# Putting the k side ahead of the q and v side when four heads are unpacked in a delta-rule attention kernel

## The chip, the cores and the metric

One Trainium2 chip; the kernel runs on 8 cores with the same program, each core on 4 of the 32 sequences. The metric is device time in microseconds (us) of the slowest core. Engines: PE (TensorE), DVE (VectorE), ACT (ScalarE), POOL (GpSimd), SP (SyncE, DMA issue only here).

## The reference

A pre-norm layer: `x = x + attn(layernorm(x))`, then `x = x + ffn(layernorm(x))`, with D = 1024, 8 heads of 128, sequences of 2048 tokens. The change lies in the attention, of which this is the core:

```python
q = _causal_depthwise_conv_silu(hidden_states @ q_w, conv_q_w)   # k and v likewise
beta = jax.nn.sigmoid(hidden_states @ b_w)
# per head, chunks of 32 tokens:
q = _l2norm(q); k = _l2norm(k)
v = v * beta[..., None]; kb = k * beta[..., None]
attn = jnp.where(tri_strict, -(kb @ jnp.swapaxes(k, -1, -2)), 0.0)
...                                     # (I - attn)^-1 by forward substitution
u = attn @ v;  w = attn @ kb
def step(S, inp):
    qi, ki, ui, wi = inp
    attn_i = jnp.where(tri_incl, qi @ jnp.swapaxes(ki, -1, -2), 0.0)
    ui = ui - wi @ S
    oi = qi @ S + attn_i @ ui
    S = S + jnp.swapaxes(ki, -1, -2) @ ui
    return (S, oi)
...
o = g * o + (1.0 - g) * v_token         # g = sigmoid(hidden_states @ mix_w + ...)
```

`_l2norm(x)` is `x * rsqrt(sum(x*x) + 1e-12)`. The feed-forward part uses ternary weights, an exact GELU and a layernorm over 4096.

## The kernel before

Each core goes through 16 stripes of 512 columns (4 sequences x 128 tokens). In phase 1 a stripe gets its layernorm statistics, the q, k, v projections with convolution and SiLU for 8 heads (the conv loop, L453 to L501), then the delta rule, then the output projection (L839). Phase 2 (from L996 on) is the feed-forward part.

The delta rule of a stripe runs over 4 blocks of 128 columns (`c4`) and 2 groups of 4 heads (`grp`), so 128 head groups in all, and each group runs through the same stages for its 4 heads (`pks`):

1. PE transposes k, v and q of each head into PSUM (L550). Heads 0 and 2 use bank P_bA, heads 1 and 3 use P_bB; a head has 384 columns there, k at 0, v at 128, q at 256. Then PE forms k k^T and k q^T of each head in its own bank (P_fA, P_fB, P_sA, P_sB; L558, L565), and k S into P_prA and P_prB (L648 is emitted later, but waits for nothing in stage 2).
2. The loop `for pk in pks` at L571, which the change takes apart. Per head, in this order: square of k and square of q with their row sums on ACT (L573, L578); copies `ktm` and `vtm` out of PSUM on DVE (L583, L586); square roots on ACT (L589, L593); on DVE the reciprocals (L597 for k, L600 for q), then five products on 128x1 columns of `scaq` (L605 1/|k|^2, L610 times -beta, L614 beta/|k|, L617 g/|q|, L620 1-g); then `Abd`, the masked and scaled k k^T (L625), `Mt`, the masked k q^T (L631), and `Xu`, v scaled, read out of P_bA or P_bB (L637).
3. PE transposes Abd back into the k columns of P_bA and P_bB (L656), ACT copies it out as C0 (L660).
4. Three rounds of squaring (L673, evacuated by DVE at L685 and ACT at L692), `Ya` on DVE (L702), five triangular products (L713 to L735), `ubd` on ACT (L740), the outputs (L758, L766), gate and norm (L778 to L806), the update of S (L814, L818), and the transpose of the output (L824, L828).

No scheduler reorders anything: each engine executes its instructions in the order in which they are emitted. `Emitter.op` derives the waits. For tiles in `reads` and `writes` these are the usual ones. A PSUM bank named in `banks` is handled as one thing, whatever columns are touched and whether it is read or written:

```python
for b in banks:
    for oeng, (sv, og) in self.bk.get(b, {}).items():
        if oeng == engine and engine == "tensor":
            continue
        add(sv[0], sv[1], selfok=True)
```

So an instruction waits for the last instruction of every engine that named the same bank before it, of its own engine too (PE excepted). Each instruction adds one to its engine's semaphore, so a wait for one also covers all that this engine was given before it.

## Time and profile before

| | us |
|---|---|
| median of 2 runs | 10,860.8 (10,750.8 and 10,970.8) |
| the profiled execution, its own time | 10,905.1 |
| its span on the slowest core (core 0) | 10,903.6 |
| spans of the other cores | 10,735.8 to 10,896.2 |
| PE busy | 6,166.3 (57 %) |
| DVE busy | 4,872.1 (45 %) |
| ACT busy | 3,755.1 (34 %) |
| granted TensorE clock, mean of the two dies | 0.693 and 0.707 |

The span is the time from the first to the last instruction of the slowest core. Busy shares are means over stages with quite different limits, so a stage has to be read by itself: which instruction was waited for, and what then went on. The head groups lie between about 220 and 7,490 us. The granted clock is TensorE's, as a share of 2.4 GHz.

### The profile page before, as it was taken

How to read it: one execution, taken by the hardware profiler on the slowest of the kernel's cores; microseconds unless marked ns; L12 is line 12 of the kernel's file. 1: busy time of each engine (PE TensorE's matmuls, PEld its weight loads, DVE VectorE, ACT ScalarE, POOL GpSimd, SP SyncE). 2: the span in 40 equal slices, each digit the busy share in tenths (PEclk: the TensorE clock that was granted, in tenths of full speed). 3: DMA queues.
4: the chain of work that ended last, by engine and by line, in shares of the span. 5: the costliest groups of instructions: out<-in, count | busy, mean ns of one | idle time of the engine just before them, and what ended most of it. 6: DMA issues, size and time to landing. Idle time of an engine off the chain costs nothing.

```text
span 10903.6 us, 157070 instructions; the slowest of 8 cores (10735.8 to 10903.6 us)
## 1 busy us (share of the span) xinstructions
PE 6166.3 (57%) x37166; PEld 2602.6 (24%) x37590; DVE 4872.1 (45%) x15599; ACT 3755.1 (34%) x13169; POOL 307.5 (3%) x1064
## 2 busy tenths in 40 slices
PE   3444444444444444444444444452588888888888
PEld 1222222222222222222222222221132222322223
DVE  4464554545545465554645545463322222222222
ACT  1433434334343433434334343334412223132221
POOL 1000000000000000000000000000000000000000
PEclk8566665756656566575666757565778889888888
DMA  3000010100001000010000000002210110101101
GB/s 46 13 16 24 5 28 1 28 24 5 24 5 28 20 9 24 5 28 9 20 24 5 27 2 24 24 1 85 66 35 24 28 31 20 37 22 31 27 21 32
DMA packets 146801, 253.68 MB, mean 23 GB/s; under 512 B 21810, under 2 KB 54772, under 8 KB 144884
## 3 DMA queue, kind: packets, MB, share of 16 engines
q1 hardware_dynamic: 65364, 134.44, 4.3%
q0 software_dynamic: 43680, 42.04, 2.9%
q10 hardware_dynamic: 36864, 67.13, 1.6%
q8 instruction: 337, 5.52, 0.2%
q14 instruction: 556, 4.55, 0.1%
HBM read 218.40 MB, written 67.11 MB: 26 GB/s over the span
## 4 chain that ended last, share of the span: by engine, by line
PE 48%; DVE 22%; issue 12%; ACT 12%; DMA 5%; DVEq 1%; another core or an unknown queue 1%; ACTq 1%; SPq 0%; POOL 0%; POOLq 0%
ACT ubd L740 4%; PE P_prA L1026 2%; PE P_prA L1095 2%; PE P_sB L1026 2%; PE P_sA L1026 2%; PE P_prB L1095 2%; PE P_sA L1095 2%; PE P_sB L1095 2%; DVE convb L475 2%; PE P_prB L1026 2%; ACT scr_s L793 2%; DVE sl_Abd L625 2%; PE P_sB L453 2%; PE P_prB L453 2%; PE P_prA L453 1%
## 5 line engine op out<-in xcount | busy, mean ns | idle before, releaser
L1044 ACT ACTIVATE h_sb<-ysb 128x512 bf16<-128x512 f32 x512 | 322.3, 630 | 720.3 <-DVE ysb L1041 720.1
L814 PE MATMUL P_prB<-ubd,sl_ktm 128*128 128x512 bf16 x256 | 149.9, 586 | 743.1 <-DVE sl_oms L787 741.5
L787 DVE SCALAR_TENSOR_TENSOR sl_oms<-P_prA,scaq,sl_ofin 128x128 bf16<-128x128 f32 x256 | 89.8, 351 | 1043.9 <-PE P_prB L758 1030.2
L656 PE MATMUL P_bA<-ident,sl_Abd 128*128 128x128 bf16 x256 | 68.0, 265 | 818.9 <-DVE sl_ktm L583 805.7
L372 ACT ACTIVATE x2s_p<-attb 128x512 bf16<-128x512 bf16 x128 | 80.5, 629 | 1261.3 <-PE P_sA L367 1121.2
L1051 ACT ACTIVATE x2s_p<-h_sb 128x512 bf16<-128x512 bf16 x512 | 322.2, 629 | 76.5 <-PE P_prA L1026 1.3
L793 ACT ACTIVATE scr_s<-sl_oms 128x128 bf16<-128x128 bf16 x512 | 158.4, 309 | 522.7 <-DVE sl_oms L787 519.3
L802 DVE RECIPROCAL scaq<-scaq 128x1 f32<-128x1 f32 x512 | 83.6, 163 | 488.1 <-ACT scaq L798 488.1
L1026 PE MATMUL P_prA<-attb,Wfc 128*128 128x512 bf16 x992 | 278.0, 429 | 4.7 <-issue 4.0
L1095 PE MATMUL P_prA<-h_sb,Wpr 128*128 128x512 bf16 x1000 | 272.2, 435 | 2.8 <-issue 1.8
L1026 PE MATMUL P_prB<-attb,Wfc 128*128 128x512 bf16 x1000 | 261.0, 405 | 2.4 <-issue 1.3
L1026 PE MATMUL P_sB<-attb,Wfc 128*128 128x512 bf16 x1000 | 259.4, 403 | 2.5 <-issue 1.4
L495 POOL COPY tails<-convb 128x12 bf16<-128x12 bf16 x384 | 74.0, 193 | 6578.6 <-DVE convb L475 6578.6
L1026 PE MATMUL P_sA<-attb,Wfc 128*128 128x512 bf16 x992 | 257.0, 402 | 2.5 <-issue 1.5
L685 DVE CAST sl_D<-P_fA 128x128 bf16<-128x128 f32 x384 | 111.9, 291 | 298.1 <-PE P_fB L673 262.2
L1095 PE MATMUL P_sA<-h_sb,Wpr 128*128 128x512 bf16 x1000 | 243.0, 401 | 1.6
L1095 PE MATMUL P_sB<-h_sb,Wpr 128*128 128x512 bf16 x1000 | 242.9, 401 | 1.6
L1095 PE MATMUL P_prB<-h_sb,Wpr 128*128 128x512 bf16 x1008 | 243.2, 401 | 1.0
L656 PE MATMUL P_bB<-ident,sl_Abd 128*128 128x128 bf16 x256 | 67.9, 265 | 287.0 <-DVE sl_Xu L637 231.9
L550 PE MATMUL P_bA<-ident,fmk 128*128 128x128 bf16 x256 | 73.9, 289 | 274.9 <-DVE bgtm L528 254.0
L656 PEld LDWEIGHTS P_bA<-ident,sl_Abd 128*128 128x128 bf16 x256 | 26.7, 104 | 843.4 <-issue 839.7
L1041 DVE TENSOR_TENSOR ysb<-P_prA,bc_f 128x512 f32<-128x512 f32 x128 | 88.5, 692 | 297.9 <-PE P_prA L1033 285.1
(425 smaller groups left out, 17636.7 us busy)
## 6 DMA issues: line engine op xcount, KB each, us to landing
xfc<-x SPq DMA_DIRECT2D x128, 256.0 KB, 3.7
attn_s<-attnsb ACTq DMA_DIRECT2D x128, 256.0 KB, 3.5
attf<-attn_s SPq DMA_DIRECT2D x128, 256.0 KB, 3.5
y<-ysb ACTq DMA_DIRECT2D x128, 256.0 KB, 3.4
xb<-x POOLq DMA_DIRECT2D x128, 128.0 KB, 3.0
gstage<-w_fcT SPq DMA_DIRECT2D x64, 256.0 KB, 2.8
gstage<-w_prT SPq DMA_DIRECT2D x64, 256.0 KB, 2.7
qstage<-w_fcT SPq DMA_DIRECT2D x8, 2048.0 KB, 8.3
```

Of the source, the lines that this page charges most:

```text
L453: e.matmul(pb[:, 0:ST], wsb[:, a * 1024 + h * 128:a * 1024 + h * 128 + 128], xbs[:, a * ST:(a + 1) * ST], start=(a == 0), stop=False),
L475: B.op("vector", lambda e, cb=cb, pb=pb: e.tensor_tensor(bass.AP(cb, 3, [[524, 128], [131, 4], [1, 128]]), pb[:, 0:ST], bc_f[:, :], ALU.mult),
L625: e.scalar_tensor_tensor(sl["Abd"][pk["i"]][:, :], pk["pf"][:, 0:128], scaq[:, sc + 7:sc + 8], maskbd[:, :], ALU.mult, ALU.mult),
L656: B.op("tensor", lambda e, pk=pk: e.transpose(pk["pb"][:, pk["bo"]:pk["bo"] + 128], sl["Abd"][pk["i"]][:, :], ident[:, :]), reads=(f"Abd{i ...
L685: co=co: e.tensor_copy(sl[dstn][pk["i"]][:, :], pk["pf"][:, co:co + 128]),
L740: B.op("scalar", lambda e, pk=pk, i=i: e.copy(ubd[pk["i"]][32 * i:32 * i + 32, 128 * i:128 * (i + 1)], pk["pf"][32 * i:32 * i + 32, 288:416]),
L793: B.op("scalar", lambda e, pk=pk, sc=sc: e.activation(scr_s[0][:, :], sl["oms"][pk["i"]][:, :], AF.Square, accum_out=scaq[:, sc + 11:sc + ...
L814: B.op("tensor", lambda e, pk=pk, pp=pp: e.matmul(pp[:, :], sl["ktm"][pk["i"]][:, :], ubd[pk["i"]][:, :], start=True, stop=True), reads=(f ...
L1026: B.op("tensor", lambda e, a=a, j=j, pb=pb: e.matmul(pb[:, 0:ST], Wfc[:, a * HFF + j * 128:a * HFF + j * 128 + 128], attb[:, a * ST:(a + 1 ...
L1044: B.op("scalar", lambda e, j=j: e.activation(h_sb[:, j * ST:(j + 1) * ST], ysb[:, :], AF.Gelu), reads=("ysb",), writes=(f"h_{j}",))
L1051: B.op("scalar", lambda e, j=j: e.activation(x2s_p2[j % 2][:, :], h_sb[:, j * ST:(j + 1) * ST], AF.Square), reads=(f"h_{j}",), writes=(f"x ...
L1095: B.op("tensor", lambda e, j=j, dcn=dcn, pb=pb: e.matmul(pb[:, 0:ST], Wpr[:, j * D + dcn * 128:j * D + dcn * 128 + 128], h_sb[:, j * ST:(j ...
```

## The change

The loop at L571 is split into six loops over the same four heads. No instruction is added or removed and no operand changes; the order on ACT and DVE does:

1. `ktm` copy (DVE), then the square of k (ACT);
2. square root for k (ACT);
3. reciprocal for k and its three products (DVE: L597, L605, L610, L614);
4. `Abd` and `Mt` (DVE);
5. square and square root for q (ACT);
6. `vtm` copy, reciprocal for q, g/|q|, 1-g, and `Xu` (DVE).

Only the emission order in the source decides the waits, so they change with it.

```diff
--- before.py
+++ after.py
@@ -569,39 +569,27 @@
                                 start=True, stop=True, tile_position=(0, 32 * i)),
                                 reads=(pk["kfn"], pk["qfn"]), banks=(pk["bkF"],))
                     for pk in pks:
-                        i_, sc = pk["i"], pk["sc"]
+                        i_ = pk["i"]
+                        B.op("vector", lambda e, pk=pk: e.tensor_copy(
+                            sl["ktm"][pk["i"]][:, :], pk["pb"][:, pk["bo"]:pk["bo"] + 128]),
+                            banks=(pk["bkB"],), writes=(f"ktm{i_}",))
                         B.op("scalar", lambda e, pk=pk: e.activation(
                             scr_s[0][:, :], pk["pb"][:, pk["bo"]:pk["bo"] + 128],
                             AF.Square, accum_out=scaq[:, pk["sc"]:pk["sc"] + 1]),
                             banks=(pk["bkB"],),
                             writes=(f"ssk{i_}", "scr0"))
-                        B.op("scalar", lambda e, pk=pk: e.activation(
-                            scr_s[0][:, :], pk["pb"][:, pk["bo"] + 256:pk["bo"] + 384],
-                            AF.Square, accum_out=scaq[:, pk["sc"] + 1:pk["sc"] + 2]),
-                            banks=(pk["bkB"],),
-                            writes=(f"ssq{i_}", "scr0"))
-                        B.op("vector", lambda e, pk=pk: e.tensor_copy(
-                            sl["ktm"][pk["i"]][:, :], pk["pb"][:, pk["bo"]:pk["bo"] + 128]),
-                            banks=(pk["bkB"],), writes=(f"ktm{i_}",))
-                        B.op("vector", lambda e, pk=pk: e.tensor_copy(
-                            sl["vtm"][pk["i"]][:, :], pk["pb"][:, pk["bo"] + 128:pk["bo"] + 256]),
-                            banks=(pk["bkB"],), writes=(f"vtm{i_}",))
+                    for pk in pks:
+                        i_, sc = pk["i"], pk["sc"]
                         B.op("scalar", lambda e, sc=sc: e.activation(
                             scaq[:, sc + 2:sc + 3], scaq[:, sc:sc + 1],
                             AF.Sqrt, bias=1e-12),
                             reads=(f"ssk{i_}",), writes=(f"sqk{i_}",))
-                        B.op("scalar", lambda e, sc=sc: e.activation(
-                            scaq[:, sc + 3:sc + 4], scaq[:, sc + 1:sc + 2],
-                            AF.Sqrt, bias=1e-12),
-                            reads=(f"ssq{i_}",), writes=(f"sqq{i_}",))
+                    for pk in pks:
+                        i_, sc = pk["i"], pk["sc"]
+                        bcol = bgtm[:, c4 * 16 + pk["q"]:c4 * 16 + pk["q"] + 1]
                         B.op("vector", lambda e, sc=sc: e.reciprocal(
                             scaq[:, sc + 4:sc + 5], scaq[:, sc + 2:sc + 3]),
                             reads=(f"sqk{i_}",), writes=(f"rsk{i_}",))
-                        B.op("vector", lambda e, sc=sc: e.reciprocal(
-                            scaq[:, sc + 5:sc + 6], scaq[:, sc + 3:sc + 4]),
-                            reads=(f"sqq{i_}",), writes=(f"rsq{i_}",))
-                        bcol = bgtm[:, c4 * 16 + pk["q"]:c4 * 16 + pk["q"] + 1]
-                        gcol = bgtm[:, c4 * 16 + 8 + pk["q"]:c4 * 16 + 8 + pk["q"] + 1]
                         B.op("vector", lambda e, sc=sc: e.tensor_mul(
                             scaq[:, sc + 6:sc + 7], scaq[:, sc + 4:sc + 5],
                             scaq[:, sc + 4:sc + 5]),
@@ -614,13 +602,8 @@
                         B.op("vector", lambda e, sc=sc, bcol=bcol: e.tensor_mul(
                             scaq[:, sc + 8:sc + 9], scaq[:, sc + 4:sc + 5], bcol),
                             reads=(f"rsk{i_}", f"bgtm{c4}"), writes=(f"rsb{i_}",))
-                        B.op("vector", lambda e, sc=sc, gcol=gcol: e.tensor_mul(
-                            scaq[:, sc + 9:sc + 10], gcol, scaq[:, sc + 5:sc + 6]),
-                            reads=(f"rsq{i_}", f"bgtm{c4}"), writes=(f"grsq{i_}",))
-                        B.op("vector", lambda e, sc=sc, gcol=gcol: e.tensor_scalar(
-                            scaq[:, sc + 10:sc + 11], gcol, -1.0, 1.0,
-                            ALU.mult, ALU.add),
-                            reads=(f"bgtm{c4}",), writes=(f"omg{i_}",))
+                    for pk in pks:
+                        i_, sc = pk["i"], pk["sc"]
                         B.op("vector", lambda e, pk=pk, sc=sc:
                              e.scalar_tensor_tensor(
                                  sl["Abd"][pk["i"]][:, :], pk["pf"][:, 0:128],
@@ -633,6 +616,33 @@
                             masku[:, :]),
                             reads=("masku",), banks=(pk["bkF"],),
                             writes=(f"Mt{i_}",))
+                    for pk in pks:
+                        i_, sc = pk["i"], pk["sc"]
+                        B.op("scalar", lambda e, pk=pk: e.activation(
+                            scr_s[0][:, :], pk["pb"][:, pk["bo"] + 256:pk["bo"] + 384],
+                            AF.Square, accum_out=scaq[:, pk["sc"] + 1:pk["sc"] + 2]),
+                            banks=(pk["bkB"],),
+                            writes=(f"ssq{i_}", "scr0"))
+                        B.op("scalar", lambda e, sc=sc: e.activation(
+                            scaq[:, sc + 3:sc + 4], scaq[:, sc + 1:sc + 2],
+                            AF.Sqrt, bias=1e-12),
+                            reads=(f"ssq{i_}",), writes=(f"sqq{i_}",))
+                    for pk in pks:
+                        i_, sc = pk["i"], pk["sc"]
+                        gcol = bgtm[:, c4 * 16 + 8 + pk["q"]:c4 * 16 + 8 + pk["q"] + 1]
+                        B.op("vector", lambda e, pk=pk: e.tensor_copy(
+                            sl["vtm"][pk["i"]][:, :], pk["pb"][:, pk["bo"] + 128:pk["bo"] + 256]),
+                            banks=(pk["bkB"],), writes=(f"vtm{i_}",))
+                        B.op("vector", lambda e, sc=sc: e.reciprocal(
+                            scaq[:, sc + 5:sc + 6], scaq[:, sc + 3:sc + 4]),
+                            reads=(f"sqq{i_}",), writes=(f"rsq{i_}",))
+                        B.op("vector", lambda e, sc=sc, gcol=gcol: e.tensor_mul(
+                            scaq[:, sc + 9:sc + 10], gcol, scaq[:, sc + 5:sc + 6]),
+                            reads=(f"rsq{i_}", f"bgtm{c4}"), writes=(f"grsq{i_}",))
+                        B.op("vector", lambda e, sc=sc, gcol=gcol: e.tensor_scalar(
+                            scaq[:, sc + 10:sc + 11], gcol, -1.0, 1.0,
+                            ALU.mult, ALU.add),
+                            reads=(f"bgtm{c4}",), writes=(f"omg{i_}",))
                         B.op("vector", lambda e, pk=pk, sc=sc:
                              e.tensor_single_scalar(
                                  sl["Xu"][pk["i"]][:, :], pk["pb"][:, pk["bo"] + 128:pk["bo"] + 256],
```

## Rows read from the trace of the kernel before

**Rows 1.** The page: its first line, and the chain that ended last by engine.

```profile
span 10903.6 us, 157070 instructions; the slowest of 8 cores (10735.8 to 10903.6 us)
...
PE 48%; DVE 22%; issue 12%; ACT 12%; DMA 5%; DVEq 1%; another core or an unknown queue 1%; ACTq 1%; SPq 0%; POOL 0%; POOLq 0%
```

**Rows 2.** Line L625: duration min/median/max in ns, first and last start.

```profile
L625 DVE SCALAR_TENSOR_TENSOR sl_Abd<-P_fA,scaq,maskbd x128: 349/350/352, 222.2 to 7453.7; 128x128 bf16<-128x128 f32 x128
```

**Rows 3.** Who waited for whom: us in total, times, longest us.

```profile
PE P_bA L656 <- DVE sl_ktm L583: 805.7, 126, 7.5
...
PE P_bB L656 <- DVE sl_Xu L637: 231.9, 128, 2.1
```

**Rows 4.** Windows: stretch, PE, PEld, DVE, ACT, POOL busy, PEclk, DMA, GB/s.

```profile
2117.70:2123.70 6.00, 0.00 (x0) 0.00 (x0) 4.95 (x37) 2.87 (x18) 0.00 (x0) 0.50 0.00 0
```

**Rows 5.** Timeline of PE, one group: start us, us, engine, line, operation.

```profile
2116.07 0.31 PE L550 MATMUL P_bA<-ident,fmq 128*128 128x128 bf16 x1
...
2123.79 0.27 PE L656 MATMUL P_bA<-ident,sl_Abd 128*128 128x128 bf16 x1 [6.11 <-DVE sl_ktm L583]
...
2125.81 0.26 PE L656 MATMUL P_bB<-ident,sl_Abd 128*128 128x128 bf16 x1 [1.76 <-DVE sl_Xu L637]
...
2126.69 0.31 PE L673 MATMUL P_fA<-sl_Abd,sl_C 128*128 128x128 bf16 x1
```

**Rows 6.** Timeline of DVE, same group: head 0, last Xu, next copy.

```profile
2117.48 0.22 DVE L583 COPY sl_ktm<-P_bA 128x128 bf16<-128x128 bf16 x1 [2.72 <-PE P_prA L648]
2117.80 0.23 DVE L586 COPY sl_vtm<-P_bA 128x128 bf16<-128x128 bf16 x1
2117.94 0.15 DVE L597 RECIPROCAL scaq<-scaq 128x1 f32<-128x1 f32 x1
2118.01 0.15 DVE L600 RECIPROCAL scaq<-scaq 128x1 f32<-128x1 f32 x1
2118.20 0.16 DVE L605 TENSOR_TENSOR scaq<-scaq 128x1 f32<-128x1 f32 x1
2118.47 0.16 DVE L610 SCALAR_TENSOR_TENSOR scaq<-scaq,bgtm 128x1 f32<-128x1 f32 x1
2118.55 0.15 DVE L614 TENSOR_TENSOR scaq<-scaq,bgtm 128x1 f32<-128x1 f32 x1
...
2118.76 0.35 DVE L625 SCALAR_TENSOR_TENSOR sl_Abd<-P_fA,scaq,maskbd 128x128 bf16<-128x128 f32 x1
2119.21 0.19 DVE L631 TENSOR_TENSOR sl_Mt<-P_fA,masku 128x32 bf16<-128x32 f32 x1
2119.32 0.28 DVE L637 TENSOR_SCALAR sl_Xu<-P_bA,scaq 128x128 bf16<-128x128 bf16 x1
2119.51 0.22 DVE L583 COPY sl_ktm<-P_bB 128x128 bf16<-128x128 bf16 x1
...
2125.39 0.28 DVE L637 TENSOR_SCALAR sl_Xu<-P_bB,scaq 128x128 bf16<-128x128 bf16 x1
2127.21 0.29 DVE L685 CAST sl_D<-P_fA 128x128 bf16<-128x128 f32 x1 [1.55 <-PE P_fB L673]
```

**Rows 7.** Groups by line: busy us, mean ns, idle before and releaser.

```profile
L610 DVE SCALAR_TENSOR_TENSOR scaq<-scaq,bgtm 128x1 f32<-128x1 f32 x512 | 81.5, 159 | 59.5 <-DVE scaq L605 3.2
...
L589 ACT ACT_TABLE_LOAD x16 | 20.5, 1283 | 0.3
```

**Rows 8.** Timeline of ACT, same group: squares and roots of head 0.

```profile
2116.48 0.28 ACT L573 ACTIVATE scr_s<-P_bA 128x128 bf16<-128x128 bf16 x1 [1.19 <-PE P_bA L550]
...
2116.94 0.28 ACT L578 ACTIVATE scr_s<-P_bA 128x128 bf16<-128x128 bf16 x1
2117.11 0.19 ACT L578 ACTIVATION_READ_ACCUMULATOR scr_s<-P_bA 128x1 f32 x1
2117.20 0.19 ACT L589 ACTIVATE scaq<-scaq 128x1 f32<-128x1 f32 x1
2117.40 0.20 ACT L593 ACTIVATE scaq<-scaq 128x1 f32<-128x1 f32 x1
```

## The prediction

> **What bounds the kernel now.** I read the page's top first [rows 1]: a span of 10,903.6 us in which the chain that ended last is PE 48 %, DVE 22 %, ACT 12 %: no engine is full, the work hands over from one engine to the next. The change sits in the head-group loop, which runs 16 x 4 x 2 = 128 times; its mask instruction L625 on bank P_fA indeed occurs 128 times, first at 222.2 us and last at 7453.7 us [rows 2]. What a group gains or loses is therefore multiplied by 128, if nothing hides it.
>
> Nothing does. The view of waits says that the transposes of Abd (L656), the first PE work behind the changed stretch, stood still for DVE in 126 groups in one bank (805.7 us, 6.4 us each) and in all 128 in the other (231.9 us) [rows 3]. In one typical group PE is idle for all of a 6.00 us window while DVE is busy 4.95 us [rows 4]. So DVE's queue sets the pace here, and the end of the stretch is the last Xu. I count from t0, the end of the last feature transposes into P_bA: 2116.07 + 0.31 = 2116.38 [rows 5]. The copy of k for head 0 starts 1.10 us later, at 2117.48, because two squares on ACT stand ahead of it; one head then takes DVE 2119.51 - 2117.48 = 2.03 us, and the last Xu ends at 2125.39 + 0.28 = 2125.67, or t0 + 9.29 [rows 6]. PE's transposes of head 1 start 0.14 us behind that, at 2125.81, and the first squaring matmul (L673) at 2126.69 = t0 + 10.31 [rows 5].
>
> **What holds the transposes.** The reader should see why Abd, ready early, is no help. P_bA serves heads 0 and 2, P_bB heads 1 and 3, and an instruction waits for the last one that every other engine has issued before it on its bank. L656 comes after the whole stretch in program order, so in P_bA it waits for Xu of head 2 and in P_bB for Xu of head 3. The trace shows it: Abd of head 0 is done by 2118.76 + 0.35 = 2119.11, yet its transpose starts at 2123.79. In the new order both Xu still precede L656. So what decides is when the last Xu ends, and the change makes that a matter of the whole DVE queue.
>
> **The change part by part.** No instruction is added or removed; per group 48 instructions of DVE and 16 of ACT change places among themselves. Spacings on DVE from rows 6: a small instruction that waits for the one before it starts 0.26 to 0.27 us after it (2117.94 to 2118.20; 2118.20 to 2118.47), one that does not wait 0.07 to 0.08 us. The gap holds over all 512: L610 has 59.5 us of idle time before it, 0.12 each [rows 7].
>
> *Opening (copies of k, squares of k).* The copy no longer waits for a square; it can start when the first square starts now, t0 + 0.10 [rows 8], and takes 0.22. The square waits for the copy, by the bank: with a handover of 0.10, the nearest row being PE to ACT, it starts at t0 + 0.42. Squares follow each other at 2116.94 - 2116.48 = 0.46 us, so the fourth starts at 0.42 + 3 x 0.46 = 1.80. The first square root comes 0.26 us after a square's start, 2.06, lasts 0.19, and the first reciprocal can start at 2.35. Now it starts at 2117.94, t0 + 1.56: all four squares have been put in front of it, and DVE has only four copies for that time.
>
> *Small instructions for k.* Per head 0.26 + 0.27 + 0.08 + 0.07 = 0.68; four heads 2.72, to 5.07. They stay one head after another, so the waits inside a head are not filled by another head.
>
> *Abd and Mt.* Per head 0.45 + 0.11 = 0.56 (2118.76, 2119.21, 2119.32); four heads 2.24, to 7.31. Mt waits for Abd as before.
>
> *Squares and roots of q on ACT.* About 0.46 + 0.20 = 0.66 us a head from 2.4 on, done by 5.1; their readers on DVE come after 7.31. I cost them at nothing; the cover is 2.2 us.
>
> *Last block.* The v copy to its reciprocal 0.14, reciprocal to gate product 0.26, then 0.07 and 0.07 to Xu, Xu to the next head's copy 0.19: 0.73. The reciprocal for q has lost what filled its wait: it was issued 0.07 behind that for k, and the two waited together. The last Xu starts at 7.31 + 4 x 0.73 - 0.19 = 10.04 and ends at 10.32.
>
> *Sum.* 10.32 - 9.29 = 1.03 us a group. Behind the last Xu the tail is as now: head 1 transposes 0.14 later, head 2 right behind it, head 3 waits for the copy of head 1; head 0, earlier by one block, waits for nobody. 128 x 1.03 = 132 us. The 16 table loads before the first root (1.28 us each [rows 7]) stay on the path in both orders. PE's hole grows by a microsecond, but its clock is already at 0.50, the 1.2 GHz level, throughout the hole [rows 4]; I cost that at nothing.
>
> The profiled execution took 10,905.1 us, so 11,037 by the sum; the median of the two runs shown, 10,860.8, lies 44 us lower, which gives **10,993 us**, 1.2 % slower.
>
> **Bounds.** The handovers between DVE and ACT in the opening are not in the trace in this form. From below: squares that don't wait for each other could follow at 0.17 + 0.19 = 0.36 us (start of the read-out plus its length [rows 8]), 3 x 0.10 less than my 0.46: 0.73 us a group. From above: 0.18 us for each handover, as from the read-out's end at 2117.30 [rows 8] to the copy at 2117.48 [rows 6]. The first square then starts at t0 + 0.50, the copies of heads 2 and 3 come out just level with ACT's rhythm (1.44 against 1.42, 1.90 against 1.88), and the first reciprocal starts at 1.90 + 0.26 + 0.19 + 0.18 = 2.53: 1.21 us a group. I take 1.03, with the handover that the rows show as the usual one. So 93 to 155 us, or 10,954 to 11,016 against the median.
>
> A rule weighed against this: the Trainium skill, "VectorE: DVE Perf Modes", section "The DRAIN you can't avoid", says that an instruction does not start until the one before has left the pipe, so that waits between Vector instructions cost nothing extra and only their number counts. By it the sum would be the second rival's, +0.37 us a group. The trace does not agree: 0.07 us without a wait, 0.26 with one.
>
> **The rivals.**
> *1. Not slower: the transposes go with Abd.* If L656 did not wait for Xu, Abd of head 3 would end at 5.07 + 3 x 0.56 + 0.35 = 7.10 and L673 start at about 7.3, 3.0 us earlier than now. But DVE's next copy (L685) is queued behind the last Xu: it could start at 10.04 + 0.19 = 10.23 instead of 2127.21 = t0 + 10.83 [rows 6]. Gain 0.60 x 128 = 77 us: 10,784, within 2 % still. It decides if the waits on the bank can be passed; the 128 of 128 waits in P_bB speak against it. Chance 0.04.
>
> *2. A wait inside DVE is free.* Then a head costs the full durations of its twelve instructions, 2.34 us (of rows 6, with 0.15 for the two not shown), 2.12 without the copy of k. Now 1.10 + 4 x 2.34 = 10.46, after 2.35 + 4 x 2.12 = 10.83: +0.37 us, 47 us, 10,908. Against it: 2.03 measured where it asks for 2.34. Chance 0.06.
>
> *3. Over 2 % slower: copies and squares of the opening run strictly one after another.* The code makes each square wait for its copy and each later copy in a bank for the square before it. If the two banks did not overlap, a head would take 0.22 + 0.10 + 0.36 + 0.18 = 0.86 us; the last square starts at 0.10 + 3 x 0.86 + 0.32 = 3.00, the first reciprocal at 3.55, 1.20 later than in my sum: 2.23 us a group, 285 us, 11,146. It passes 2 % from 1.70 us a group, that is from a first reciprocal at t0 + 3.0. Against it: heads 0 and 1 are in different banks, and DVE is idle. Chance 0.10.
>
> **How the numbers follow.** My case has 0.78; 0.02 is left for none of these. 2 % is about what a measurement of this kernel can tell from no change: the two runs shown lie at 10,750.8 and 10,970.8. My case's own range on the median is 10,954 to 11,016; with that spread of about 1 % either way, and rival 2 inside it, I give 10,860 to 11,130. Rival 3 and some 0.07 of my own case, where the spread carries it over, make slower by over 2 % 0.17; a gain over 2 % has no mechanism here, 0.02; the rest, 0.81, is within 2 %.
>
> **What would show it.** In the changed kernel's trace: the copy of k at t0 + 0.1 and four of them in a row; the first reciprocal (k) at t0 + 2.35 (rival 3: over 3.0); Abd of the four heads 0.56 us apart, from t0 + 5.1; the last Xu's end at t0 + 10.3; L656 still 0.14 us behind Xu, with PE's idle time before it now nearly all in P_bA (from about t0 + 1.3 to 9.7). I am wrong if L656 starts before the last two Xu have ended, if the head blocks of small instructions take under 0.5 us, or if the first reciprocal is at t0 + 1.6 as now.

## The result and the profile after

The changed kernel took 11,063.5 us (median; 10,901.3 to 11,298.5) beside 10,910.4 us for the kernel before on the same chip (10,750.8 to 11,067.4). The ratio leaves out the slow executions, in which the cores of a die lag at a lower granted clock, while the medians count them; it is 1.0152 [1.0078, 1.0226]: slower by 1.5 %. Its interval reaches past the 2 % that the prediction had named, so the times alone do not show on which side of 2 % the loss lies; the trace below does, with some 158 us of 10,900, or 1.4 %. The 11,063 lies inside the predicted range (10,860 to 11,130). The profiled execution took 11,037.2 us, 132.1 more than the profiled one of before. That this is the predicted sum to the microsecond is luck, as the first reading shows.

The page after, first line and chain by engine, to be held against [rows 1]; then the line of Abd (L608 now), with its first and last start, against [rows 2]:

```profile
span 11035.7 us, 157222 instructions; the slowest of 8 cores (10889.9 to 11035.7 us)
...
PE 46%; DVE 21%; ACT 14%; issue 12%; DMA 5%; DVEq 1%; ACTq 1%; another core or an unknown queue 1%; SPq 0%; POOL 0%; POOLq 0%
```

```profile
L608 DVE SCALAR_TENSOR_TENSOR sl_Abd<-P_fA,scaq,maskbd x128: 349/350/352, 221.2 to 7616.8; 128x128 bf16<-128x128 f32 x128
```

From the first group to the last the kernel before took 7453.7 - 222.2 = 7231.5 us, the one after 7616.8 - 221.2 = 7395.6: 164.1 us more over 127 intervals, 1.29 us a group. These are the slowest cores. The same reading on each of the eight gives 7,230.7 to 7,239.6 before and 7,384.3 to 7,398.3 after, on the mean 7,235.4 and 7,393.3: 157.9 us, 1.24 us a group. So the loss is 1.24 us against the 1.03 predicted, and the two profiled executions show only 132 because the rest of the after's was 32 us shorter, in stages that no edit touches. The six cores whose spans lie close together in both executions (cores 2 to 7) agree with the stretch: 10,741.7 us on the mean before, 10,899.0 after, 157 us more. Below, the mean of this stretch over the eight cores is the measure for what a group costs; the cores of one run lie 9 to 20 us apart in it, so differences of some 10 us say nothing.

One group of the changed kernel follows (t0 = 2152.10 + 0.31 = 2152.41). PE first (columns: start us, us, engine, line, operation), against [rows 5]:

```profile
2152.10 0.31 PE L550 MATMUL P_bA<-ident,fmq 128*128 128x128 bf16 x1
...
2162.37 0.26 PE L666 MATMUL P_bA<-ident,sl_Abd 128*128 128x128 bf16 x1 [8.68 <-DVE sl_vtm L633]
2163.09 0.27 PE L666 MATMUL P_bB<-ident,sl_Abd 128*128 128x128 bf16 x1 [0.46 <-ACT sl_C L670]
...
2163.91 0.27 PE L666 MATMUL P_bB<-ident,sl_Abd 128*128 128x128 bf16 x1 [0.43 <-ACT sl_C L670]
2163.98 0.31 PE L683 MATMUL P_fA<-sl_Abd,sl_C 128*128 128x128 bf16 x1
```

DVE's queue of the same group, against [rows 6]:

```profile
2152.51 0.23 DVE L573 COPY sl_ktm<-P_bA 128x128 bf16<-128x128 bf16 x1 [1.73 <-PE P_bB L550]
...
2153.37 0.23 DVE L573 COPY sl_ktm<-P_bA 128x128 bf16<-128x128 bf16 x1 [0.31 <-ACT scr_s L576]
2153.94 0.23 DVE L573 COPY sl_ktm<-P_bB 128x128 bf16<-128x128 bf16 x1 [0.35 <-ACT scr_s L576]
2155.00 0.16 DVE L590 RECIPROCAL scaq<-scaq 128x1 f32<-128x1 f32 x1 [0.83 <-ACT scaq L583]
2155.27 0.16 DVE L593 TENSOR_TENSOR scaq<-scaq 128x1 f32<-128x1 f32 x1
...
2155.61 0.15 DVE L602 TENSOR_TENSOR scaq<-scaq,bgtm 128x1 f32<-128x1 f32 x1
2155.68 0.16 DVE L590 RECIPROCAL scaq<-scaq 128x1 f32<-128x1 f32 x1
...
2157.72 0.35 DVE L608 SCALAR_TENSOR_TENSOR sl_Abd<-P_fA,scaq,maskbd 128x128 bf16<-128x128 f32 x1
...
2158.29 0.35 DVE L608 SCALAR_TENSOR_TENSOR sl_Abd<-P_fB,scaq,maskbd 128x128 bf16<-128x128 f32 x1
...
2159.97 0.22 DVE L633 COPY sl_vtm<-P_bA 128x128 bf16<-128x128 bf16 x1
2160.11 0.15 DVE L636 RECIPROCAL scaq<-scaq 128x1 f32<-128x1 f32 x1
2160.37 0.16 DVE L639 TENSOR_TENSOR scaq<-bgtm,scaq 128x1 f32<-128x1 bf16 x1
...
2162.67 0.28 DVE L647 TENSOR_SCALAR sl_Xu<-P_bB,scaq 128x128 bf16<-128x128 bf16 x1
2164.50 0.29 DVE L695 CAST sl_D<-P_fA 128x128 bf16<-128x128 f32 x1 [1.55 <-PE P_fB L683]
```

ACT in the opening, against [rows 8] (each ACTIVATE of L576 is followed by its read-out, left out here):

```profile
2152.83 0.28 ACT L576 ACTIVATE scr_s<-P_bA 128x128 bf16<-128x128 bf16 x1 [1.52 <-DVE sl_ktm L573]
...
2153.40 0.28 ACT L576 ACTIVATE scr_s<-P_bB 128x128 bf16<-128x128 bf16 x1 [0.20 <-PE P_prB L658]
...
2153.92 0.28 ACT L576 ACTIVATE scr_s<-P_bA 128x128 bf16<-128x128 bf16 x1
...
2154.44 0.28 ACT L576 ACTIVATE scr_s<-P_bB 128x128 bf16<-128x128 bf16 x1
...
2154.70 0.47 ACT L583 ACTIVATE scaq<-scaq 128x1 f32<-128x1 f32 x4
```

Read from t0: first copy 0.10, first square 0.42, first reciprocal 2.59, first Abd 5.31, v copy of the last block 7.56, end of the last Xu 2162.95 = 10.54, first squaring matmul 11.57, first copy of D1 12.09. Before, the last three stood at 9.29, 10.31 and 10.83 [rows 5, 6]: 1.25 to 1.26 us later, handed on unchanged.

The waits after (waited for: us in total, times, longest us), against [rows 3]:

```profile
PE P_bA L666 <- DVE sl_vtm L633: 1158.1, 128, 10.5
DVE scaq L590 <- ACT scaq L583: 130.3, 128, 2.3
PE P_bB L666 <- ACT sl_C L670: 109.6, 250, 0.8
```

PE's two waits for DVE (805.7 and 231.9 us) have become one, in P_bA, of 9.0 us a group. The profile names the copy of v in that row; by the code it is Xu of head 2, which ends at 2162.23, 0.14 us before the transpose. The row of P_bB has two waits a group. That of head 1's transpose is by the code still one for DVE: it starts at 2163.09, 0.14 us behind the end of the last Xu, and the ACT copy named beside it belongs to the other bank. Only head 3's transpose waits for ACT (0.43 us, for head 1's copy). The second line is new: once a group DVE stands for the first square root, 1.02 us on the mean with the 16 table loads in it, 0.83 in the group shown; before, only the 16 groups with a table load showed such a wait (12.9 us in all). And the last block has lost its filling (groups by line; busy, mean ns, idle before and releaser), beside [rows 7]:

```profile
L639 DVE TENSOR_TENSOR scaq<-bgtm,scaq 128x1 f32<-128x1 bf16 x512 | 81.6, 159 | 54.9 <-DVE scaq L636 2.0
```

This product, L617 in the kernel before, had 0.8 us of idle time ahead of all its 512 there.

### The profile page after: what moved, and what is told of

The parts are those of the page before. It is cut to its first block, busy times and chain, and to the rows that moved or that the text cites. A ratio compares the mean times of both kernels' runs of the same rounds, so it can differ in the third digit from the quotient of the medians.

```text
span 11035.7 us, 157222 instructions; the slowest of 8 cores (10889.9 to 11035.7 us)
## 1 busy us (share of the span) xinstructions
PE 6231.9 (56%) x37590; PEld 2595.0 (24%) x37590; DVE 4910.1 (44%) x15599; ACT 3721.1 (34%) x13169; POOL 307.6 (3%) x1064
## 4 chain that ended last, share of the span: by engine, by line
PE 46%; DVE 21%; ACT 14%; issue 12%; DMA 5%; DVEq 1%; ACTq 1%; another core or an unknown queue 1%; SPq 0%; POOL 0%; POOLq 0%
ACT ubd L750 4%; PE P_prA L1036 2%; PE P_prA L1105 2%; PE P_sB L1036 2%; PE P_sA L1036 2%; PE P_sB L1105 2%; PE P_sA L1105 2%; PE P_prB L1105 2%; DVE convb L475 2%; PE P_prB L1036 2%; ACT scr_s L803 2%; DVE sl_Abd L608 2%; PE P_sA L453 2%; PE P_sB L453 1%; PE P_prA L453 1%
## 5 line engine op out<-in xcount | busy, mean ns | idle before, releaser
L666 PE MATMUL P_bA<-ident,sl_Abd 128*128 128x128 bf16 x256 | 67.8, 265 | 1158.4 <-DVE sl_vtm L633 1158.1
L824 PE MATMUL P_prA<-ubd,sl_ktm 128*128 128x512 bf16 x256 | 149.8, 585 | 664.9 <-DVE sl_oms L797 479.3
L670 ACT COPY sl_C<-P_bA 128x128 bf16<-128x128 bf16 x256 | 69.0, 270 | 708.2 <-DVE scaq L642 679.9
L666 PEld LDWEIGHTS P_bA<-ident,sl_Abd 128*128 128x128 bf16 x256 | 26.7, 104 | 1182.8 <-issue 1179.5
```

What stands on the lines that cost most here:

```text
L666: B.op("tensor", lambda e, pk=pk: e.transpose(pk["pb"][:, pk["bo"]:pk["bo"] + 128], sl["Abd"][pk["i"]][:, :], ident[:, :]), reads=(f"Abd{i ...
L824: B.op("tensor", lambda e, pk=pk, pp=pp: e.matmul(pp[:, :], sl["ktm"][pk["i"]][:, :], ubd[pk["i"]][:, :], start=True, stop=True), reads=(f ...
```

## The experiments

The theory: the loss is made on DVE's queue, between the first copy of k and the last Xu, because the bank holds the transposes until the last Xu; its parts are an opening in which DVE waits for four squares, and a last block whose waits are no longer filled. The chief rivals: the bank hold is not what sets the end; the order of instructions on DVE does not matter, only their number; the loss sits in ACT or PE behind Xu. In every experiment all instructions are kept and only their places move. All times stand beside runs of the kernel before on the same chip.

| kernel | time / before | first to last Abd, us | against before | against after |
|---|---|---|---|---|
| after | 1.0152 [1.0078, 1.0226] | 7393.3 | +157.9 | 0 |
| e1_root_each | 1.0057 [0.9983, 1.0132] | 7280.4 | +45.0 | -112.9 |
| e9_squares_first | one run, 1.012 | 7387.8 | +152.4 | -5.5 |
| e2_last_block_by_op | 1.0008 [0.9931, 1.0084] | 7331.0 | +95.6 | -62.3 |
| e8_k_side_by_op_only | 0.9924 [0.9906, 0.9942] | 7140.6 | -94.8 | -252.7 |
| e3_block_behind_transposes | 0.9946 [0.9889, 1.0002] | 7213.1 | -22.3 | -180.2 |
| e4_block_split_late | 0.9712 [0.9686, 0.9738] | 6925.0 | -310.4 | -468.3 |
| e7_old_loop_block_late | 0.9716 [0.9669, 0.9763] | 6885.1 | -350.3 | -508.2 |
| e5_k_side_by_op | 0.9514 [0.9421, 0.9607] | 6705.0 | -530.4 | -688.3 |
| e10_k_only_first | 0.9474 [0.9419, 0.9529] | 6697.8 | -537.6 | -695.5 |
| e6_copy_ahead_in_old_loop | one run, 1.032 | 7616.9 | +381.5 | +223.6 |

### The opening: e1 and e9

e1 puts each square root of k right behind its square, by joining the first two of the six loops:

```diff
                             writes=(f"ssk{i_}", "scr0"))
-                    for pk in pks:
-                        i_, sc = pk["i"], pk["sc"]
                         B.op("scalar", lambda e, sc=sc: e.activation(
                             scaq[:, sc + 2:sc + 3], scaq[:, sc:sc + 1],
                             AF.Sqrt, bias=1e-12),
```

> The changed kernel, with the square root for k emitted right behind each head's square of k instead of behind all four. Theory (the group waits for DVE's queue, and that for the first reciprocal, which all four squares hold up): the first reciprocal moves from t0 + 2.59 to about t0 + 1.85 (behind the fourth copy of k), the last Xu with it by 0.7 us a group: some 90 us less than the changed kernel, about 0.7 % over the kernel before. Rival (the loss sits in the last block, where the reciprocal for q has lost its cover, not in the opening): the last Xu stays where it is, no gain over the changed kernel.

Measured: the first reciprocal at t0 + 1.71 instead of 2.59, the last Xu's end at 9.65 instead of 10.54, 112.9 us off the whole stretch, 0.89 us a group. DVE, where the first reciprocal now comes 0.14 us behind the fourth copy, without a wait:

```profile
2123.63 0.23 DVE L573 COPY sl_ktm<-P_bB 128x128 bf16<-128x128 bf16 x1 [0.38 <-ACT scr_s L576]
2123.77 0.15 DVE L588 RECIPROCAL scaq<-scaq 128x1 f32<-128x1 f32 x1
```

What is saved at the first reciprocal arrives whole at the last Xu (0.88 and 0.89) and in the stretch (0.89). So the opening is on the path, microsecond for microsecond, and shortening it takes back 113 of the 158 us.

e9 asks why the opening was 0.24 us longer than predicted: the four squares first, then the four copies.

```diff
                     for pk in pks:
                         i_ = pk["i"]
-                        B.op("vector", lambda e, pk=pk: e.tensor_copy(
-                            sl["ktm"][pk["i"]][:, :], pk["pb"][:, pk["bo"]:pk["bo"] + 128]),
-                            banks=(pk["bkB"],), writes=(f"ktm{i_}",))
                         B.op("scalar", lambda e, pk=pk: e.activation(
...
                             writes=(f"ssk{i_}", "scr0"))
                     for pk in pks:
+                        i_ = pk["i"]
+                        B.op("vector", lambda e, pk=pk: e.tensor_copy(
+                            sl["ktm"][pk["i"]][:, :], pk["pb"][:, pk["bo"]:pk["bo"] + 128]),
+                            banks=(pk["bkB"],), writes=(f"ktm{i_}",))
+                    for pk in pks:
```

> The changed kernel with the opening turned round: the four squares of k first, then the four copies. Theory for the part of the loss that the sum missed (a square that must also check DVE's copy follows the one before at 0.52 to 0.57 us, one that only waits for ACT itself at 0.46): squares 0.46 us apart, starting at t0 + 0.10, the fourth at 1.48; the copies then wait for the squares, the last at about 2.3, and the first reciprocal starts at about t0 + 2.45. Rival (a square's rhythm has nothing to do with the copies): 0.52 us or more between squares here too, first reciprocal at 2.6 or later.

ACT and DVE in e9 (same columns as above):

```profile
2159.46 0.28 ACT L573 ACTIVATE scr_s<-P_bA 128x128 bf16<-128x128 bf16 x1 [1.19 <-PE P_bA L550]
...
2159.98 0.28 ACT L573 ACTIVATE scr_s<-P_bB 128x128 bf16<-128x128 bf16 x1
...
2160.44 0.28 ACT L573 ACTIVATE scr_s<-P_bA 128x128 bf16<-128x128 bf16 x1
...
2160.90 0.28 ACT L573 ACTIVATE scr_s<-P_bB 128x128 bf16<-128x128 bf16 x1
```

```profile
2161.76 0.23 DVE L580 COPY sl_ktm<-P_bB 128x128 bf16<-128x128 bf16 x1
2161.91 0.15 DVE L592 RECIPROCAL scaq<-scaq 128x1 f32<-128x1 f32 x1
```

With the copies out of the way the squares are 0.52, 0.46 and 0.46 us apart; in the changed kernel they were 0.57, 0.52 and 0.52, although the copies of heads 1 to 3 had ended 0.27 us or more before the squares of these heads started. What differs is how many engines a square has to wait for. The Emitter issues one wait instruction (EVENT_SEMAPHORE at L46, on ACT's sequencer ACTq) for each of them. In the changed kernel's group there are three between the first square and the second (for PE, whose last transpose into the bank had ended at 2152.73, for DVE and for ACT itself) and two between the second and the third:

```profile
L46 ACTq EVENT_SEMAPHORE  x3: 17/17/17, 2153.2 to 2153.3; - x3
...
L46 ACTq EVENT_SEMAPHORE  x2: 17/17/17, 2153.8 to 2153.9; - x2
```

In e9's group the second and third squares are 0.46 us apart, with one wait between them, ACT's own:

```profile
L46 ACTq EVENT_SEMAPHORE  x1: 17/17/17, 2160.4 to 2160.4; - x1
```

Over all 128 groups the same holds: 0.46 us with one wait, 0.52 with two, 0.57 with three, in e9 (256, 96 and 32 gaps) as in the changed kernel (256 gaps with two, 128 with three) and in the kernel before (512 with one). So each further wait costs 0.05 to 0.06 us, for whichever engine, even when it has long been fulfilled; what ACT does in that time the trace does not show. This makes 0.23 us of the 0.24. Nothing is gained by e9 all the same: the copies now wait for the squares of their bank, the reciprocal queues behind the fourth of them, and starts at t0 + 2.55. The stretch stays as it is, within what the cores differ by.

### The order inside DVE's blocks: e2 and e8

e2 takes the last block (vtm, reciprocal, g/|q|, 1-g, Xu, head after head) apart by operation: four copies, four reciprocals, and so on.

```diff
                             banks=(pk["bkB"],), writes=(f"vtm{i_}",))
+                    for pk in pks:
+                        i_, sc = pk["i"], pk["sc"]
                         B.op("vector", lambda e, sc=sc: e.reciprocal(
                             scaq[:, sc + 5:sc + 6], scaq[:, sc + 3:sc + 4]),
                             reads=(f"sqq{i_}",), writes=(f"rsq{i_}",))
+                    for pk in pks:
...
```

> The changed kernel, with the last block by operation: four copies of v, four reciprocals, four gate products, four 1-g, four Xu. Same instructions. Theory (a DVE instruction that waits for the one before it costs 0.26 us, one that does not 0.07): the block shrinks from 4 x 0.73 = 2.92 to about 4 x 0.54 = 2.16 us, 0.76 us a group, 97 us less than the changed kernel, about 0.6 % over the kernel before. Rival (a wait between two instructions of DVE is free, only their number counts): no difference to the changed kernel.

The last Xu ended at t0 + 9.92 in groups without a further stall, 0.62 us earlier; 0.58 of it is still there at the first copy of D1 (11.51), and the stretch shows 62.3 us, 0.49 us a group. Expected were 97. Direction and place are as the theory has it, the size is two thirds; what took the last 0.09 us behind D1 was not traced.

e8 does the same to the k side alone (reciprocals, squares, products with -beta, then the four Abd, then beta/|k| and Mt) and leaves the last block as it is.

```diff
                             reads=(f"sqk{i_}",), writes=(f"rsk{i_}",))
+                    for pk in pks:
+                        i_, sc = pk["i"], pk["sc"]
                         B.op("vector", lambda e, sc=sc: e.tensor_mul(
                             scaq[:, sc + 6:sc + 7], scaq[:, sc + 4:sc + 5],
                             scaq[:, sc + 4:sc + 5]),
                             reads=(f"rsk{i_}",), writes=(f"rs2{i_}",))
+                    for pk in pks:
...
```

> The changed kernel, with only the k side on DVE by operation (four reciprocals, four products, four scalings, four Abd, four beta products, four Mt); the last block stays ahead of the transposes. Theory (what DVE's queue takes from the first reciprocal to the last Xu sets the time, and waits inside it cost 0.19 us each): the block of copies of v starts at about t0 + 5.6 instead of 7.56, the last Xu ends at about 8.6 instead of 10.5: 1.9 us a group less than the changed kernel, 240 us, so 0.7 us a group or 0.8 % under the kernel before, bank hold and late start notwithstanding. Rival (the late first reciprocal is the whole loss): level with the changed kernel, 1.5 % over.

DVE in e8; "x4" stands for four instructions in a row, with their time from the first start to the last end:

```profile
2246.51 0.46 DVE L589 RECIPROCAL scaq<-scaq 128x1 f32<-128x1 f32 x4 [0.83 <-ACT scaq L583]
2246.91 0.48 DVE L594 TENSOR_TENSOR scaq<-scaq 128x1 f32<-128x1 f32 x4
2247.34 0.48 DVE L602 SCALAR_TENSOR_TENSOR scaq<-scaq,bgtm 128x1 f32<-128x1 f32 x4
2247.85 0.35 DVE L609 SCALAR_TENSOR_TENSOR sl_Abd<-P_fA,scaq,maskbd 128x128 bf16<-128x128 f32 x1
2248.11 0.34 DVE L609 SCALAR_TENSOR_TENSOR sl_Abd<-P_fB,scaq,maskbd 128x128 bf16<-128x128 f32 x1
```

From the first reciprocal to the first Abd the three kinds take 1.34 us for four heads, where head by head the four kinds took 2.72; Abd follows Abd after 0.26 us instead of 0.57. The last Xu ends at t0 + 8.61 instead of 10.54, and the stretch is 253 us shorter than after's, 95 shorter than before's. The same 15,599 DVE instructions, in another order, turn the change from 1.5 % slower into 0.8 % faster.

This also settles the rule that the prediction had weighed. The Trainium skill, "VectorE: DVE Perf Modes", section "The DRAIN you can't avoid", has a chain of copies take the same time with and without waits between them, and adds that a next instruction that is not held starts earlier. The second agrees with the 0.07 us here. The first does not hold for these short instructions: the same ones are 253 us apart by order alone.

### What holds the transposes: e3, e4 and e7

e3 emits the last block behind the transposes of Abd and their copies to C0:

```diff
+                    for pk in pks:
+                        i_ = pk["i"]
+                        B.op("tensor", lambda e, pk=pk: e.transpose(
+                            pk["pb"][:, pk["bo"]:pk["bo"] + 128], sl["Abd"][pk["i"]][:, :],
...
                     for pk in pks:
                         i_, sc = pk["i"], pk["sc"]
                         gcol = bgtm[:, c4 * 16 + 8 + pk["q"]:c4 * 16 + 8 + pk["q"] + 1]
                         B.op("vector", lambda e, pk=pk: e.tensor_copy(
                             sl["vtm"][pk["i"]][:, :], pk["pb"][:, pk["bo"] + 128:pk["bo"] + 256]),
...
-                        B.op("tensor", lambda e, pk=pk: e.transpose(
-                            pk["pb"][:, pk["bo"]:pk["bo"] + 128], sl["Abd"][pk["i"]][:, :],
...
```

> The changed kernel, with the last block (copy of v, q scalars, Xu) emitted behind the transposes of Abd and their copies C0, so that these no longer wait for Xu by the bank. Theory: the transposes follow Abd (from about t0 + 5.8, the fourth at 7.5), but the first copy of the squaring (D1) is still queued behind the last Xu on DVE, at about t0 + 10.7 instead of 12.1: 1.4 us a group less than the changed kernel, 180 us, so about level with the kernel before (-0.1 us a group). Rival (the bank does not hold the transposes, it is only DVE's total work): no difference to the changed kernel.

PE's last transpose, then DVE's last Xu and first copy of D1 (t0 = 2145.20 in this group):

```profile
2152.70 0.27 PE L644 MATMUL P_bB<-ident,sl_Abd 128*128 128x128 bf16 x1 [0.29 <-DVE sl_Abd L608]
```

```profile
2155.63 0.28 DVE L668 TENSOR_SCALAR sl_Xu<-P_bB,scaq 128x128 bf16<-128x128 bf16 x1
2155.82 0.28 DVE L695 CAST sl_D<-P_fA 128x128 bf16<-128x128 f32 x1
```

The last transpose starts at t0 + 7.50 instead of 11.50: without Xu ahead of it in the bank it goes 0.15 us behind its Abd. So the bank was the hold. But D1 starts at 10.62, only 1.47 us earlier, because DVE's queue now has the last block in front of it. The 4 us that PE gained wait on DVE; the loss against before is gone and no more.

e4 then clears DVE's queue as well: Xu behind the copies of the first squaring round, vtm and the q scalars behind Ya.

```diff
-                        B.op("vector", lambda e, pk=pk: e.tensor_copy(
-                            sl["vtm"][pk["i"]][:, :], pk["pb"][:, pk["bo"] + 128:pk["bo"] + 256]),
...
                                         writes=(f"{dstn}{i_}",))
+                        if lvl[0][0] == "D1":
+                            for pk in pks:
+                                i_, sc = pk["i"], pk["sc"]
+                                B.op("vector", lambda e, pk=pk, sc=sc:
+                                     e.tensor_single_scalar(
+                                         sl["Xu"][pk["i"]][:, :], pk["pb"][:, pk["bo"] + 128:pk["bo"] + 256],
...
                             writes=(f"Ya{i_}",))
+                    for pk in pks:
+                        i_, sc = pk["i"], pk["sc"]
+                        gcol = bgtm[:, c4 * 16 + 8 + pk["q"]:c4 * 16 + 8 + pk["q"] + 1]
+                        B.op("vector", lambda e, pk=pk: e.tensor_copy(
+                            sl["vtm"][pk["i"]][:, :], pk["pb"][:, pk["bo"] + 128:pk["bo"] + 256]),
...
```

> As the run before, but Xu is emitted behind the copies of the first squaring round and the copy of v with the q scalars behind Ya, where DVE waits for PE and ACT anyway. Theory: the transposes follow Abd and the first D1 starts at about t0 + 8.1 instead of 12.1; four Xu give back some 0.5 us in the second round; 3.5 us a group less than the changed kernel, 450 us, and 2.2 us a group less than the kernel before, 285 us or 2.6 %. Rival (the moved DVE work reappears on the path further on): no more than the run before gains, level with the kernel before.

```profile
2113.33 0.26 PE L644 MATMUL P_bB<-ident,sl_Abd 128*128 128x128 bf16 x1 [0.30 <-DVE sl_Abd L608]
```

```profile
2113.91 0.29 DVE L673 CAST sl_D<-P_fA 128x128 bf16<-128x128 f32 x1 [0.43 <-PE P_fB L661]
```

PE and DVE of e4 with t0 = 2105.82: the last transpose at 7.51, as in e3, and D1 at 8.09 instead of 10.62. The stretch loses 468 us against after. The whole kernel is 2.9 % faster than before.

e7 asks how much of that needs the changed order of the k side: the loop of the kernel before, with only Xu and vtm moved to the places that they have in e4.

```diff
--- before.py
-                        B.op("vector", lambda e, pk=pk: e.tensor_copy(
-                            sl["vtm"][pk["i"]][:, :], pk["pb"][:, pk["bo"] + 128:pk["bo"] + 256]),
-                            banks=(pk["bkB"],), writes=(f"vtm{i_}",))
...
-                        B.op("vector", lambda e, pk=pk, sc=sc:
-                             e.tensor_single_scalar(
-                                 sl["Xu"][pk["i"]][:, :], pk["pb"][:, pk["bo"] + 128:pk["bo"] + 256],
...
+                        if lvl[0][0] == "D1":
+                            for pk in pks:
...
```

> The kernel before with its one loop over heads, only Xu emitted behind the first squaring round's copies and the copy of v behind Ya, as in the run with the split block. Theory (what pays is that the transposes no longer wait for Xu, not that the k side goes first): a head in the loop shrinks from 2.03 to about 1.52 us, Abd of head 3 ends at about t0 + 7.0 and L656 of head 3 at 7.1, 0.4 us ahead of the run with the split block; 2.5 us a group less than the kernel before, some 320 us or 3 %. Rival (the split of the loop is needed for the gain): level with the kernel before, or at most 1 % under it.

0.9716 [0.9669, 0.9763], the same as e4; in the stretch it is 40 us shorter still (D1 at t0 + 7.67). So the split of the loop was no precondition of the gain. Two things pay here, and the fourth Abd tells them apart: first the kernel before (t0 = 2116.38), then e7 (t0 = 2054.64).

```profile
2124.83 0.35 DVE L625 SCALAR_TENSOR_TENSOR sl_Abd<-P_sB,scaq,maskbd 128x128 bf16<-128x128 f32 x1
```

```profile
2061.23 0.35 DVE L622 SCALAR_TENSOR_TENSOR sl_Abd<-P_sB,scaq,maskbd 128x128 bf16<-128x128 f32 x1
```

```profile
2061.73 0.26 PE L647 MATMUL P_bB<-ident,sl_Abd 128*128 128x128 bf16 x1 [0.69 <-DVE sl_Abd L622]
```

The fourth Abd starts at t0 + 6.59 instead of 8.45, because the copy of v and Xu have left DVE's queue in front of it; no bank holds Abd. Of the 3.16 us that D1 gains (7.67 instead of 10.83), 1.86 are there by then. The other 1.30 come behind Abd, where the last transpose now follows it by 0.15 us instead of waiting for Xu. Why the kernel guards by bank at all: the Trainium skill, "PSUM — Partial Sum Buffer", section "PSUM bank collisions raise a hardware error", asks for waits by bank (and quadrant of partitions), not by address; no run here shows what happens without them. What the runs show is the guard's price where a reader of other columns is emitted first: 4.0 us at the last transpose (11.50 in the changed kernel, 7.50 in e3), and 1.30 us of D1 between before and e7. The 350 us between these two hold the shorter DVE queue as well.

### Both together: e5 and e10, and the first edit alone: e6

e5 is e4 with e8's order on the k side, no other edit; of that order the part not yet shown:

```diff
-                        B.op("vector", lambda e, sc=sc, bcol=bcol: e.tensor_mul(
-                            scaq[:, sc + 8:sc + 9], scaq[:, sc + 4:sc + 5], bcol),
-                            reads=(f"rsk{i_}", f"bgtm{c4}"), writes=(f"rsb{i_}",))
...
                              writes=(f"Abd{i_}",))
+                    for pk in pks:
+                        i_, sc = pk["i"], pk["sc"]
+                        bcol = bgtm[:, c4 * 16 + pk["q"]:c4 * 16 + pk["q"] + 1]
+                        B.op("vector", lambda e, sc=sc, bcol=bcol: e.tensor_mul(
+                            scaq[:, sc + 8:sc + 9], scaq[:, sc + 4:sc + 5], bcol),
+                            reads=(f"rsk{i_}", f"bgtm{c4}"), writes=(f"rsb{i_}",))
```

> As the run with the split block (Xu and the q side late), and the k side on DVE by operation: four reciprocals, four products, four scalings, four Abd, then the rest. Theory (0.07 us for an instruction that does not wait): from the first reciprocal at t0 + 2.59 the fourth Abd starts at about 4.5 instead of 7.0; then the squares of q on ACT, done at about 5.0, hold the transposes in their banks, so L656 of head 3 at about 5.8 and the first D1 at 6.4: 1.7 us a group less than the split block, 220 us, so 4.5 to 5 % under the kernel before. Rival (waits between DVE instructions are free): level with the split block, 2.9 % under.

Its stretch is 220 us shorter than e4's, 1.73 us a group; the first copy of D1 comes at t0 + 6.48. The gains of e4 and e8 nearly add up: 468 + 253 = 721 beside the 688 measured.

e10 goes on from e5: squares of k ahead of the copies, squares and roots of q behind the squaring rounds.

```diff
                             writes=(f"ssk{i_}", "scr0"))
+                    for pk in (pks[0], pks[2], pks[1], pks[3]):
+                        i_ = pk["i"]
+                        B.op("vector", lambda e, pk=pk: e.tensor_copy(
+                            sl["ktm"][pk["i"]][:, :], pk["pb"][:, pk["bo"]:pk["bo"] + 128]),
...
                                      writes=(f"Xu{i_}",))
                     for pk in pks:
+                        i_, sc = pk["i"], pk["sc"]
+                        B.op("scalar", lambda e, pk=pk: e.activation(
+                            scr_s[0][:, :], pk["pb"][:, pk["bo"] + 256:pk["bo"] + 384],
...
```

> As the run before, with the squares of k ahead of the copies, and the squares and roots of q emitted behind the squaring rounds, where ACT waits about 2.1 us for the first triangular product. Theory: first reciprocal at about t0 + 2.3, L656 of head 3 at 4.7, first D1 at 5.3: another 1.1 us a group, 140 us, so some 6 % under the kernel before, less up to 0.3 us a group if the squares of q reach into the triangular products. Rival (the end of the group is by now set further down, by ACT): no gain over the run before.

The expected gain did not come: 7.2 us in the stretch, less than two cores of one run differ by. DVE in e10, t0 = 2112.25:

```profile
2114.36 0.55 DVE L580 COPY sl_ktm<-P_bB 128x128 bf16<-128x128 bf16 x2
2114.83 0.43 DVE L591 RECIPROCAL scaq<-scaq 128x1 f32<-128x1 f32 x4
```

The first reciprocal stays at t0 + 2.58, queued behind copies that wait for squares, as in e9. That explains some 0.3 us of the 1.1 expected. Head 3's transpose came at t0 + 5.57 instead of 4.7, since head 2's stood 0.41 us for ACT's copy of head 0 out of the same bank, and D1 at 6.24, 0.24 ahead of e5's, of which the stretch shows only 0.06 a group. So the time came out as the rival beside the expectation had it; its reason, that ACT sets the end further down, is not shown, and where the last 0.18 us went was not traced. With 0.9474 [0.9419, 0.9529] e10 has the lowest time of all, though e5's interval (0.9421 to 0.9607) holds it.

e6 makes only the first of the change's moves, in the loop of the kernel before: the copy of k ahead of its square.

```diff
--- before.py
                         i_, sc = pk["i"], pk["sc"]
+                        B.op("vector", lambda e, pk=pk: e.tensor_copy(
+                            sl["ktm"][pk["i"]][:, :], pk["pb"][:, pk["bo"]:pk["bo"] + 128]),
+                            banks=(pk["bkB"],), writes=(f"ktm{i_}",))
                         B.op("scalar", lambda e, pk=pk: e.activation(
...
-                        B.op("vector", lambda e, pk=pk: e.tensor_copy(
-                            sl["ktm"][pk["i"]][:, :], pk["pb"][:, pk["bo"]:pk["bo"] + 128]),
-                            banks=(pk["bkB"],), writes=(f"ktm{i_}",))
```

> The kernel before, with only the copy of k put ahead of its square in the old loop: the change's opening without the split into loops. Theory (each square now waits for DVE's copy, and the copy of v for both squares, by the bank): the handover of each head stands open on DVE, from the copy of k to the first reciprocal about 1.5 us instead of 0.46; a head takes about 3.1 us instead of 2.03, less 1.0 us once at the start: 3 to 3.5 us a group more, some 400 us, 3.5 to 4 % slower than before. Rival (an earlier copy of k is a gain in itself): 1.0 us a group less, 1.2 % faster.

Measured: 381.5 us more than before in the stretch, 3.00 us a group, and 3.2 % on the whole in one run. Who waited for whom in e6:

```profile
DVE sl_vtm L586 <- ACT scaq L589: 536.9, 489, 1.4
```

The square of each head now waits for a copy that stands behind the head before on DVE, and the copy of v waits 1.1 us a head. The profile names the square root in that row because it ended last; by the code the copy waits for the square of q, which reads the same bank. ACT can no longer run ahead. In the changed kernel it is the split into loops that keeps this price down to the 1.03 us by which the first reciprocal is late (2.59 beside 1.56).

## Why the prediction was right, point by point

- **What sets the end.** "An instruction waits for the last one that every other engine has issued before it on its bank": L666 stood for DVE in 128 of 128 groups and started 0.14 us behind the Xu of head 2 (2161.95 + 0.28 = 2162.23, then 2162.37). e3 showed it from the other side: with Xu emitted later, the transposes follow their Abd.
- **The opening is the term that was mis-sized.** The copy came at 0.10 and the first square at 0.42, as worked out. But the squares were set 0.46 us apart, from a row in which a square had one wait ahead of it, for ACT's own last one; here they had three, two and two, and came 0.57, 0.52 and 0.52 apart. The first reciprocal was at 2.59, not 2.35, and beyond the upper bound's 2.53 too: that bound had given 0.18 us to each handover between the engines and still kept the squares' rhythm at 0.46. The excess of the undisturbed group's sum (1.25 beside 1.03) is all here. The four copies "in a row" were not so either: the third and fourth waited 0.31 and 0.35 us for squares, which cost nothing, as the reciprocal waited longer.
- **Small instructions for k.** 0.68 a head, as predicted (2155.00 to 2155.68); four heads to the first Abd 2.72.
- **Abd and Mt.** 0.56 to 0.57 a head beside 0.56; the v copy at 7.56, 0.25 behind the predicted 7.31: the 0.24 of the opening, carried on.
- **Squares and roots of q at nothing.** The last root started at 2157.19, t0 + 4.78; its first reader came at 7.70. The cover was there.
- **Last block.** 0.72 to 0.73 a head, the last Xu's end at 10.54 beside 10.32. The filling that was lost shows as the 54.9 us ahead of L639.
- **Tail.** Head 1's transpose 0.14 us behind the last Xu, head 2 right behind (2163.22), head 3 held for head 1's copy (0.43 us), then the squaring 0.07 later: as described.
- **The sum.** 1.03 predicted, 1.25 in one undisturbed group, 1.24 a group on the mean of the cores, so 159 us instead of 132; 1.24 lies just above the upper bound of 1.21, and 11,063 above the 10,954 to 11,016 that the central case allowed; only the margin added for the spread of the times holds it, which is in part luck. The forecast in time, 10,993, was 70 us low, of which 50 are the median of before, 10,860.8 in two runs and 10,910.4 in more, and the other 21 (153.0 - 132) of the size of the opening's excess (0.21 x 128 = 27).
- **Rival 1** (transposes go with Abd) fell in the changed kernel. But e3 built its condition and confirmed its working: D1 0.19 us behind the last Xu, at 10.62, where it had put 10.23, or 10.47 with the opening's 0.24 added.
- **Rival 2** (a wait inside DVE is free) fell: 0.26 us with a wait and 0.07 without, as before, and e8's 253 us for order alone.
- **Rival 3** (copies and squares strictly one after another) fell: its squares would be 0.86 us apart, the first reciprocal at 3.55. It was the right place to look, though: the truth lay between it and the central case.

## What to carry to other kernels

Count an instruction's price where it stands in its queue: a short instruction that waits for its neighbour cost 0.26 us here, one that does not 0.07, so running four heads by operation rather than head by head was worth 253 us with nothing removed. When waits go by bank, look at which reader of the bank is emitted ahead of the instruction on the path, and emit it behind instead; then ask whether the queue that evacuates the next step is clear, or the gain only waits there (e3 against e4). An opening in which one engine collects all its inputs before the other may start is paid in full, even when no work is added. And a spacing read from a row holds only for an instruction that waits for as many engines: each further one cost 0.05 to 0.06 us here.

## What the runs showed of the hardware that was not expected

**A wait costs time even when it has long been fulfilled.** ACT's squares with row sums came 0.46 us apart with one wait instruction between them, 0.52 with two and 0.57 with three, in every kernel whose trace has squares directly behind each other, and whether the further wait was for DVE (the changed kernel) or for PE (e9's first gap). On the opening, where DVE stands for the squares, this was nearly the whole of what the prediction had missed (0.23 of 0.24 us).

**One pair of cores is slower in a stage that the change does not touch.** Before and after, the spans of cores 0 and 1 were some 115 to 170 us longer than those of the other six, but not the head groups, where all eight agree within 15 us. In e8 it was cores 4 and 5 (10,774.8 and 10,780.4 beside 10,636 to 10,646), in e2 none. A window in the feed-forward part of the kernel before, core 0 and core 2 (stretch, PE, PEld, DVE, ACT, POOL busy, PEclk, DMA, GB/s):

```profile
8000.00:10500.00 2500.00, 2133.76 (x8031) 741.56 (x8193) 612.75 (x811) 633.14 (x979) 62.08 (x117) 0.85 0.12 27
```

```profile
8000.00:10500.00 2500.00, 2123.76 (x8614) 755.90 (x8611) 646.19 (x856) 676.46 (x1047) 66.33 (x125) 0.91 0.12 28
```

PE is as busy on both, the mean granted clock is 0.85 beside 0.91, and the slower core has 5 % fewer weight loads done in the same time (8,193 against 8,611). In the head groups' hole the clock was at 0.50, the 1.2 GHz level, in both kernels. Why one pair is granted less stays open; for small effects it means that a stretch of the trace resolved some 10 in 7,200 us, where times of the whole kernel scatter by 2 %.
